# Another order of the pieces of the recurrent layers on three engines, and buffers cleared by ScalarE instead of GpSimd

## The chip, the cores and the metric

One core of a Trainium2 chip runs the whole program. The metric is device time in microseconds (us), the median of several runs; one further execution was profiled.

## The reference

The input x (4 batches, 512 tokens, 512 channels) passes through three recurrent layers and then one cross-attention layer with 16 heads over a context of 1024 tokens. What is computed in a recurrent layer, cut to its core:

```
xn = layer_norm(x);  sx = xn shifted by one token - xn
x5 = xn + sx * (stack + tanh((xn + sx*maa_x) @ w1) @ w2)      # five mixed streams k w v r g
w = exp(-exp(time_decay + tanh(x5.w @ td1) @ td2))            # decay
r, k, v = x5.r @ Wr.T, x5.k @ Wk.T, x5.v @ Wv.T;  g = silu(x5.g @ Wg.T)
for each token: a = k v^T;  out = r (u*a + s);  s = a + w*s   # per head, 32 heads of 16
x = x + (group_norm(out) * g) @ Wo.T
xn2 = layer_norm(x);  x = x + sigmoid(xr2 @ Wfr.T) * (square(relu(xk2 @ Wfk.T)) @ Wfv.T)
```

## The kernel before

The work of a layer is cut into 8 units (4 batches, 2 halves of 256 tokens), so there are 24 units in three layers. They run as a software pipeline: step s (from -1 to 25) works on four units at once, and the code names them `n = s + 1`, `b = s`, `c = s - 1` and `e = s - 2`. From step 2 to step 22 all four are there; steps -1 to 1 fill the pipeline and steps 23 to 25 empty it.

- Unit n: the first norm (`norm_a`: column sums s1, mean m1, square sums s2, inverse i1), the shift, then `lora` (w1), `lora_three` (w2 for streams w, v, k, in halves 0 and 1), `lora_two` (w2 for r, g), `decay_in`/`decay_out`, and the big projections `stream` v, k, r, g, two halves each (v0, v1, ...). VectorE makes the mixed streams: `mixing` adds the stack to a w2 tile and multiplies (L1506, two instructions for a stream and half), `mixed` adds xn (L1512).
- Unit b: the recurrence in leaves of 8 tokens. VectorE forms products of k and r in three levels (`level1`, `level2`, `level4`), TensorE sums them over the heads (`products` P0a to P4d), VectorE multiplies by v and adds up (`values`, `gather`, `own_values`). Keys and values are turned by token (`values_by_token` VT0, VT1; `keys_by_token` KT0, KT1), `updates` make the state updates of each leaf (tiles U00 to U13), ScalarE copies them into the scan's input (`update`), VectorE scans (`scan`, L1607, once for each pair of channel blocks, 0 and 1), ScalarE turns the states (`states_turned` t0 to t3), VectorE lays them out in blocks (`blocks`, L1624), TensorE applies them (`own_outputs`, `outputs`), and the group norm follows (`group_mean`, `group_square`, `group_variance`, `group_scale`, `normed_back`, `group_affine`, `gated`).
- Unit c: `out_product` (wo0, wo1), `residual`, the second norm (`norm_c`).
- Unit e: the feed-forward products fr0, fr1, fk0, fk1, fv0, fv1 (`feed`), and `unit_out`.

The order of the pieces on TensorE, ScalarE and VectorE is written out by hand, one loop over s for each engine, and each engine takes its pieces strictly in that order; semaphores keep them apart. Nothing else decides the order. Matmul results go through four rings of PSUM banks: a_ring (3 banks, unit n), b_ring (2 banks, the P, VT, KT, U and N tiles of unit b), o_ring (1 bank, O0 and O1), c_ring (2 banks, units c and e). A tile may be filled when the tile one round earlier in its ring has been emptied by ScalarE or VectorE. So the lists of tiles (`A_TILES`, `B_TILES`, `C_TILES`) fix which tile waits for which, and the lists of steps (`LEAF_DVE`, `STATE_ACT`, `STATE_DVE`) fix the counts of the semaphores; they must follow the order of the loops.

GpSimd's queue loads the eight weight matrices of a step (1 MB each) in turn into three slots; each load waits for the last product that read the matrix three turns before. SyncE's queue loads x, stores x and moves the values into a sparse layout (`load_vm`: four transfers of 64 KB for each pair, after VT1 and after U03).

At the start SyncE issues x, five small tables (the last of them the attention's `gate`) and the small weights. GpSimd makes masks, issues three weight loads and clears three buffers (`v_m`, `rz`, `d_in`), whose first use is in step 0. ScalarE waits for all five small tables, takes the tanh of `gate` (L1062), and only then copies the first norm's column sums (L1071). VectorE waits for three of the tables. The attention afterwards is not touched by the change.

Of the kernel before, what the change touches and what calls it, by code (L numbers as in the profile page):

```python
# [13 lines left out]
P = 128  # L14
# [28 lines left out]
NSLOT = 3  # L43
# [49 lines left out]
def other_tiles():  # L93
# [6 lines left out]
    for n in range(HEADS + LAG + 1):  # L100
        tiles += [(n // HPT - 1, "out", "dve")] if n % HPT == HPT - 1 and n >= HPT else []
        tiles += [(n - LAG, "t", "dve")] if 0 <= n - LAG < HEADS else []
        for b, name in beside(n):
# [6 lines left out]
           ("w2w1", "dve"), ("w2v1", "dve"), ("w2k1", "dve"), ("td1", "act"), ("td2_0", "act"), ("td2_1", "act"), ("v0", "act"), ("w2r0",  # L110
           "dve"), ("w2g0", "dve"), ("v1", "act"), ("w2r1", "dve"), ("w2g1", "dve"), ("k0", "act"), ("k1", "act"), ("r0", "act"), ("r1",
           "act"), ("g0", "act"), ("g1", "act")]
B_TILES = [("VT0", "act"), ("VT1", "act"), ("P0a", "dve"), ("P0b", "dve"), ("P1", "dve"), ("P2a", "dve"), ("P2b", "dve"), ("P4a", "dve"),
           ("P4b", "dve"), ("P4c", "dve"), ("P4d", "dve"), ("KT0", "act"), ("KT1", "act"), ("U00", "act"), ("U01", "act"), ("U02", "act"),
# [3 lines left out]
C_TILES = [(2, "fr0", "act"), (2, "fk0", "act"), (2, "fr1", "act"), (1, "wo0", "dve"), (2, "fk1", "act"), (1, "wo1", "dve"), (1, "s1",  # L118
# [131 lines left out]
def build(nc, a):  # L250
    ctx = ExitStack()
    with ctx:
# [342 lines left out]
        def _(pe):  # L595
# [321 lines left out]
            for s in range(-1, ITS + 2):  # L917
# [4 lines left out]
                if 0 < n and has_n:  # L922
                    norm_a(n, "s1")
                if has_b:
                    values_by_token(b)
                if has_e:
                    feed(e, "fk", 0)
# [3 lines left out]
                if 0 < n and has_n:  # L931
                    norm_a(n, "m1")
                if has_b:
                    products(b, "P1")
                    products(b, "P2a")
# [5 lines left out]
                if has_b:  # L941
                    products(b, "P2b")
                if 0 < n and has_n:
                    norm_a(n, "s2")
                if has_c:
                    out_product(c, 0)
                if 0 < n and has_n:
                    norm_a(n, "i1")
                if has_e:
# [1032 lines left out]
```

## Time and profile before

| | us |
|---|---|
| median of 3 runs (lowest, highest) | 3427.61 (3419.62, 3432.42) |
| the profiled execution | 3429.59 |
| its span, first to last instruction | 3427.8 |
| mean granted TensorE clock, as a share of 2.4 GHz | 0.983 |

In the rows below PE is TensorE, PEld its weight load, DVE VectorE, ACT ScalarE, POOL GpSimd, SP SyncE. L719 is line 719 of the kernel. A duration of a matmul is modelled, so a matmul's end can lie a little past the start of the next one. In a timeline the brackets at the end give the idle time of the engine in front of the row, and what ended it.

### The profile page before, as it was taken

The numbers are of one execution on the slowest core, as the hardware profiler recorded it, in microseconds if no ns is written. First come the engines' busy times: TensorE is split into PE (matmuls) and PEld (weight loads), VectorE is DVE, ScalarE is ACT, GpSimd is POOL, SyncE is SP. The second block draws the span as 40 slices with busy tenths as digits, with TensorE's granted clock in tenths as the row PEclk, the third lists the DMA queues.
The fourth block names the chain that finished last, engine by engine and source line by source line (L and its number), as shares of the span: only waits on it lengthen the run. The fifth ranks groups of instructions, "written<-read, shape, count | busy, mean of one in ns | idle before, by whom it ended". The sixth has DMA issues, their size and how long they took to land.

```text
span 3427.8 us, 77273 instructions
## 1 busy us (share of the span) xinstructions
PE 3237.9 (94%) x33008; PEld 2413.7 (70%) x33008; DVE 2647.3 (77%) x3721; ACT 1881.6 (55%) x3107; POOL 233.3 (7%) x460
## 2 busy tenths in 40 slices
PE   5889999999999999999999999998799899998998
PEld 4567777777777777777777777776566566665666
DVE  3888888988888888888888888886447566566566
ACT  2455555655555556555555565554345656556555
POOL 1000000000000000000000000000011010010110
PEclk9899999999999999999999999999899999999999
DMA  3123233233332332333323323324234223133221
GB/s 111 57 74 112 101 109 122 94 125 109 111 113 99 110 122 94 110 124 112 112 105 105 121 95 110 110 106 148 71 98 113 50 66 110 38 87 101 57 67 52
DMA packets 91923, 336.80 MB, mean 98 GB/s; under 512 B 16704, under 2 KB 37824, under 8 KB 65600
## 3 DMA queue, kind: packets, MB, share of 16 engines
q0 software_dynamic: 39936, 234.91, 20.9%
q1 hardware_dynamic: 51216, 93.68, 8.6%
q8 instruction: 264, 4.33, 0.5%
q10 hardware_dynamic: 432, 3.28, 0.2%
q14 instruction: 75, 0.61, 0.1%
HBM read 252.11 MB, written 16.78 MB: 78 GB/s over the span
## 4 chain that ended last, share of the span: by engine, by line
PE 61%; DVE 28%; ACT 7%; issue 3%; DMA 0%; SPq 0%; ACTq 0%; DVEq 0%
PE psum L719 25%; DVE rw L1624 7%; DVE rw L1607 6%; PE psum L728 5%; DVE rw L1506 5%; PE psum L894 5%; PE psum L912 4%; PE psum L864 3%; PE psum L854 3%; PE psum L884 3%; DVE rw L1512 3%; ACT rw L1201 2%; DVE psum L1714 2%; PE psum L674 2%; PE psum L869 2%
## 5 line engine op out<-in xcount | busy, mean ns | idle before, releaser
L719 PE MATMUL psum<-rw 128*128 128x256 f32 x6144 | 1408.4, 385 | 21.6 <-ACT rw L1142 9.3
L719 PEld LDWEIGHTS psum<-rw 128*128 128x128 f32 x6144 | 1151.7, 191 | 225.9 <-issue 56.3
L1624 DVE TENSOR_TENSOR rw<-rw 128x2048 f32<-128x2048 f32 x192 | 432.6, 2284 | 3.7 <-ACT rw L1201 2.5
L1714 DVE CUSTOM_DVE_ANT_0 psum<-psum,mem 128x1024 f32<-128x1024 f32 x256 | 313.5, 1225 | 85.5 <-PE psum L884 85.2
L1275 ACT ACTIVATE rest<-psum,mem 128x1024 f32<-128x1024 f32 x256 | 285.0, 1113 | 80.1 <-DVE mem L1714 78.5
L1506 DVE SCALAR_TENSOR_TENSOR rw<-psum,rw 128x256 f32<-128x256 f32 x480 | 196.7, 477 | 102.4 <-PE psum L674 50.7
L894 PE MATMUL psum<-ident,rest 128*128 128x128 f32 x2048 | 271.0, 276 | 0.2 <-ACT mem L1268 0.2
L894 PEld LDWEIGHTS psum<-ident,rest 128*128 128x128 f32 x2048 | 236.6, 142 | 38.7 <-issue 13.3
L1901 POOL DMA_DIRECT2D rw<-big_dram x192 | 101.5, 529 | 2369.0 <-PE psum L719 2357.3
L884 PE MATMUL psum<-side 128*128 128x512 f32 x512 | 212.3, 496 | 23.0 <-ACT rest L1275 20.7
L1268 ACT ACTIVATE mem<-psum 128x512 f32<-128x512 f32 x256 | 151.9, 594 | 146.4 <-PE psum L894 146.4
L1184 ACT ACTIVATE rw<-psum 128x512 f32<-128x512 f32 x192 | 197.2, 1134 | 52.2 <-PE psum L769 52.1
L1607 DVE TENSOR_TENSOR_SCAN rw<-rw 128x2112 f32<-128x2112 f32 x48 | 218.3, 4549 | 9.0 <-ACT rw L1184 9.0
L728 PE MATMUL psum<-rw 128*128 128x512 f32 x432 | 211.3, 608 | 8.6 <-DVE rw L1584 5.6
L793 PE MATMUL psum<-rw 128*32 128x128 f32 x6144 | 197.5, 278 | 9.1 <-DVE rw L1624 5.4
L1719 DVE COPY mem<-psum 128x512 f32<-128x512 f32 x256 | 175.8, 687 | 37.8 <-PE psum L894 37.8
L793 PEld LDWEIGHTS psum<-rw 128*32 128x32 f32 x6144 | 162.9, 111 | 44.3 <-issue 35.4
L1201 ACT ACTIVATE rw<-rw 128x1024 f32<-128x1024 f32 x96 | 190.0, 2034 | 0.0
L1594 DVE TENSOR_TENSOR rw<-psum,rw 128x512 f32<-128x512 f32 x168 | 115.7, 689 | 89.6 <-PE psum L728 89.6
L1916 POOL DMA_DIRECT2D side<-mem x256 | 123.3, 490 | 741.4 <-DVE mem L1690 622.4
L1218 ACT ACTIVATE rw<-psum,rw 128x256 f32<-128x256 f32 x96 | 48.9, 559 | 190.6 <-PE psum L804 190.6
L1080 ACT ACTIVATE rw<-rw 128x256 f32<-128x256 f32 x192 | 99.7, 589 | 95.0 <-DVE rw L1456 95.0
(151 smaller groups left out, 4539.6 us busy)
## 6 DMA issues: line engine op xcount, KB each, us to landing
rw<-big_dram POOLq DMA_DIRECT2D x192, 1024.0 KB, 5.1
side<-mem POOLq DMA_DIRECT2D x256, 128.0 KB, 4.1
rw<-xs_dram SPq DMA_DIRECT2D x32, 512.0 KB, 3.3
side<-mem SPq DMA_DIRECT2D x256, 64.0 KB, 2.0
rw<-rw SPq DMA_DIRECT2D x192, 64.0 KB, 1.9
xs_dram<-rw SPq DMA_DIRECT2D x24, 512.0 KB, 2.6
rw<-x_dram SPq DMA_DIRECT2D x16, 512.0 KB, 3.5
mem<-xs_dram SPq DMA_DIRECT2D x16, 512.0 KB, 4.4
```

The costliest lines, as they stand in the source:

```text
L719: last = mm(t[:, o * TC:(o + 1) * TC], big[:, k, P * m:P * m + P], src[:, k, 0:TC], start=k == 0, stop=k == KT - 1, skip_group_check=True)
L728: b_ring.fill(mm(t, blk, src, start=True, stop=True), it, name)
L793: last = mm(t[32 * q:32 * q + 32, o, s, :], rz[:, k, c, 32 * m:32 * m + 32], s_bd[:, half, NM * i + m, :], start=False, stop=c == 3, skip_ ...
L884: last = mm(t[:, sh, :], q_side[group % 2][:, h, P * q:P * q + P].bitcast(F32R), k_side[group % 2][:, h, sh * 512:sh * 512 + 512].bitcast( ...
L894: last = nc.tensor.transpose(tokens(t, o), tokens(probs[:, n % HPT, :], first + o), ident[:])
L1184: b_ring.empty(f(to, t, ACT.Copy), it, f"U{pair}{q}")
L1201: state_act.inc(f(to, s_in[:, k % 2, :, 0:NC], ACT.Copy), it, f"t{k}")
L1275: s_ring.empty(f(probs[:, n % HPT, :].rearrange("p (a s) -> p a s", a=2), s_ring.bank(n, "s"), ACT.Exp, scale=-1.0, bias=mx[:, n % 8:n % 8 ...
L1506: last = stt(to[:, m, :], t[:, o * TC:(o + 1) * TC], par(layer, MAAS, KT * FAN[s] + m), sxa[:, m, :], ALU.add, ALU.mult)
L1607: state_dve.inc(nc.vector.tensor_tensor_scan(s_flat, d_flat, s_flat, 0.0, ALU.mult, ALU.add), it, f"scan{pair}")
L1624: state_dve.inc(tt(s_bd[:, half, :, :].rearrange("p c (h j) -> p c h j", h=4), own, place, ALU.mult), it, f"b{k}{half}")
L1714: maxima.inc(nc.vector.tensor_tensor_reduce(t, t, mbias.rearrange("p (a s) -> p a s", a=2), 1.0, 3.4e38, ALU.add, ALU.min, accum_out=mx[:, ...
```

## The change

The loops of the three engines get another order, the lists of tiles and steps follow, and the clearing at the start moves. On TensorE: fk0 and P0a, P0b come ahead of s1 of unit n; VT0, VT1 come after fr1; P4a comes after wo0; KT0, KT1 come after wo1, ahead of fk1, P4b and `lora`; `own_outputs(b, 0)` comes after fv1 and not between `updates(b, 0, 0)` and `lora_three(n, 1)`; v0 comes ahead of `updates(b, 1, 0)` and `decay_out`; `outputs(b, 0, *)` come together ahead of v1, and `lora_two(n, 0)` behind v1; k0, k1, r0 are issued in one run; `normed_back(b, 0)` comes after g0, g1. On VectorE `own_values` comes ahead of `level2`, scan 0 ahead of `mixed` v, scan 1 behind `group_mean(b, 0)` and the second half of `mixing` for r and g, `group_scale` 0 and 1 stand together, and `mixed` k goes behind the first four blocks. On ScalarE `spread_queries` goes between KT0 and KT1, the four updates of pair 0 stand together, and `scan_inputs(b, 1)` goes ahead of v0. The clearing of `v_m`, `rz` and (now only its first column) `d_in`, and gate's tanh, go to ScalarE behind the first norm; ScalarE's wait for the five tables goes in front of its `xa` instructions, and VectorE waits for five tables and not three.

Cut to its core (the lists of steps and `A_TILES` follow the loops; in the loops the `if` lines around the calls are left out):

```diff
-B_TILES = [("VT0", "act"), ("VT1", "act"), ("P0a", "dve"), ("P0b", "dve"), ("P1", "dve"), ("P2a", "dve"), ("P2b", "dve"), ("P4a", "dve"),
-("P4b", "dve"), ("P4c", "dve"), ("P4d", "dve"), ("KT0", "act"), ("KT1", "act"), ("U00", "act"), ("U01", "act"), ("U02", "act"),
+B_TILES = [("P0a", "dve"), ("P0b", "dve"), ("P1", "dve"), ("P2a", "dve"), ("VT0", "act"), ("VT1", "act"), ("P2b", "dve"), ("P4a", "dve"),
+("KT0", "act"), ("KT1", "act"), ("P4b", "dve"), ("P4c", "dve"), ("P4d", "dve"), ("U00", "act"), ("U01", "act"), ("U02", "act"),
...
-C_TILES = [(2, "fr0", "act"), (2, "fk0", "act"), (2, "fr1", "act"), (1, "wo0", "dve"), (2, "fk1", "act"), (1, "wo1", "dve"), (1, "s1",
+C_TILES = [(2, "fr0", "act"), (2, "fk0", "act"), (2, "fr1", "act"), (1, "wo0", "dve"), (1, "wo1", "dve"), (2, "fk1", "act"), (1, "s1",
...
   feed(e, "fr", 0)
-  norm_a(n, "s1")
-  values_by_token(b)
   feed(e, "fk", 0)
   products(b, "P0a")
   products(b, "P0b")
+  norm_a(n, "s1")
+  products(b, "P1")
   norm_a(n, "m1")
-  products(b, "P1")
   products(b, "P2a")
   feed(e, "fr", 1)
...
-  products(b, "P2b")
+  values_by_token(b)
   norm_a(n, "s2")
+  products(b, "P2b")
   out_product(c, 0)
+  products(b, "P4a")
   norm_a(n, "i1")
+  out_product(c, 1)
+  keys_by_token(b)
   feed(e, "fk", 1)
-  out_product(c, 1)
-  products(b, "P4a")
   products(b, "P4b")
   lora(n)
   products(b, "P4c")
   products(b, "P4d")
-  keys_by_token(b)
   lora_three(n, 0)
   updates(b, 0, 0)
-  own_outputs(b, 0)
   norm_c(c, "s1")
...
   decay_in(n)
   feed(e, "fv", 1)
-  decay_out(n)
-  updates(b, 1, 0)
+  own_outputs(b, 0)
   stream(n, "v", 0)
...
+  updates(b, 1, 0)
+  decay_out(n)
   outputs(b, 0, 0)
+  outputs(b, 0, 1)
+  stream(n, "v", 1)
   lora_two(n, 0)
-  stream(n, "v", 1)
-  outputs(b, 0, 1)
-  updates(b, 1, 1)
   norm_c(c, "s2")
...
-  lora_two(n, 1)
   outputs(b, 1, 0)
   outputs(b, 1, 1)
-  stream(n, "k", 0)
-  stream(n, "k", 1)
+  updates(b, 1, 1)
+  lora_two(n, 1)
   own_outputs(b, 1)
-  stream(n, "r", 0)
   norm_c(c, "i1")
...
+  stream(n, "k", 0)
+  stream(n, "k", 1)
+  stream(n, "r", 0)
   outputs(b, 2, 0)
   outputs(b, 2, 1)
...
   outputs(b, 3, 1)
...
-  normed_back(b, 0)
   stream(n, "g", 0)
   stream(n, "g", 1)
+  normed_back(b, 0)
   normed_back(b, 1)
...
-act.wait_ge(start_loaded, 16 * 5)
-f(gate[:, 1:2], gate[:, 0:1], ACT.Tanh).then_inc(gate_ready, 1)
...
   act.wait_ge(tiles.full, tiles.full_at(it, name))
...
-for n in ("s1", "sq", "s2", "xa"):
+for n in ("s1", "sq", "s2"):
   norm_a(0, n)
+act.wait_ge(start_loaded, 16 * 5)
+norm_a(0, "xa")
+def cleared(t):
+  f(t, ones[:, 0:1].broadcast_to((P, t.shape[1])), ACT.Copy, scale=0.0).then_inc(zeroed, 1)
+f(gate[:, 1:2], gate[:, 0:1], ACT.Tanh).then_inc(gate_ready, 1)
+cleared(part_of("v_m"))
+cleared(part_of("rz"))
+f(d_in[:, :, :, 0:1], ones[:, 0:64].rearrange("p (k j o) -> p k j o", k=2, o=1), ACT.Copy, scale=0.0).then_inc(zeroed, 1)
...
   feed(e, "fr", 0)
+  norm_a(n, "s1")
+  feed(e, "fk", 0)
+  norm_a(n, "sq")
   by_token(b, "VT0", v_t)
   by_token(b, "VT1", v_t)
-  norm_a(n, "s1")
-  norm_a(n, "sq")
-  feed(e, "fk", 0)
   norm_a(n, "s2")
...
   norm_a(n, "xa")
+  by_token(b, "KT0", k_t)
+  spread_queries(b)
+  by_token(b, "KT1", k_t)
   feed(e, "fk", 1)
+  scan_inputs(b, 0)
   lora(n)
-  by_token(b, "KT0", k_t)
-  by_token(b, "KT1", k_t)
-  scan_inputs(b, 0)
   update(b, 0, 0)
   update(b, 0, 1)
+  update(b, 0, 2)
+  update(b, 0, 3)
   norm_c(c, "s1")
...
-  update(b, 0, 2)
-  update(b, 0, 3)
   decay_in(n)
-  spread_queries(b)
   carry(b, 0)
   states_turned(b, 0)
   states_turned(b, 1)
+  scan_inputs(b, 1)
+  stream(n, "v", 0)
+  update(b, 1, 0)
   decay_out(n)
-  stream(n, "v", 0)
-  scan_inputs(b, 1)
-  update(b, 1, 0)
-  update(b, 1, 1)
   norm_c(c, "sq")
...
+  update(b, 1, 1)
+  norm_c(c, "s2")
...
   stream(n, "v", 1)
...
   update(b, 1, 3)
...
-  norm_c(c, "s2")
...
+  stream(n, "k", 0)
   carry(b, 1)
   states_turned(b, 2)
-  stream(n, "k", 0)
   states_turned(b, 3)
...
   group_square(b, 0)
   stream(n, "k", 1)
-  stream(n, "r", 0)
-  group_deviation(b, 0)
   norm_c(c, "xa")
...
-  group_affine(b, 0)
+  stream(n, "r", 0)
+  group_deviation(b, 0)
+  stream(n, "r", 1)
   group_square(b, 1)
   group_deviation(b, 1)
...
+  group_affine(b, 0)
   group_affine(b, 1)
...
-  stream(n, "r", 1)
   stream(n, "g", 0)
   stream(n, "g", 1)
...
-dve.wait_ge(start_loaded, 16 * 3)
+dve.wait_ge(start_loaded, 16 * 5)
...
   dve.wait_ge(tiles.full, tiles.full_at(it, name))
...
   level1(b)
+  own_values(b)
   level2(b)
-  own_values(b)
+  norm_a(n, "m1")
   values(b, "P1", 0, 1, 0)
   values(b, "P2a", 1, 2, 0)
-  norm_a(n, "m1")
-  gather(b, "P1", "o1", 0, 1)
   level4(b)
-  values(b, "P2b", 0, 2, 1)
   norm_a(n, "rc")
+  gather(b, "P1", "o1", 0, 1)
...
   residual(c, 0)
+  values(b, "P2b", 0, 2, 1)
   norm_a(n, "xn")
   gather(b, "P2a", "o2a", 1, 2)
+  values(b, "P4a", 1, 4, 0)
+  gather(b, "P2b", "o2b", 0, 2)
   norm_a(n, "sx")
   norm_a(n, "lm")
-  values(b, "P4a", 1, 4, 0)
-  gather(b, "P2b", "o2b", 0, 2)
-  gather(b, "P4a", "o4a", 1, 4)
   values(b, "P4b", 0, 4, 1)
-  gather(b, "P4b", "o4b", 0, 4)
   residual(c, 1)
+  gather(b, "P4a", "o4a", 1, 4)
+  gather(b, "P4b", "o4b", 0, 4)
   values(b, "P4c", 1, 4, 2)
   values(b, "P4d", 0, 4, 3)
+  mixing(n, "wvk", 0)
   gather(b, "P4c", "o4c", 1, 4)
   gather(b, "P4d", "o4d", 0, 4)
-  mixing(n, "wvk", 0)
   mixing(n, "wvk", 1)
   mixed(n, "w")
+  scan(b, 0)
   mixed(n, "v")
-  scan(b, 0)
-  mixed(n, "k")
   unit_out(e, 0)
-  blocks(b, 0, 0)
   unit_out(e, 1)
...
+  blocks(b, 0, 0)
   blocks(b, 0, 1)
-  blocks(b, 1, 0)
   norm_c(c, "m1")
-  mixing(n, "rg", 0)
+  blocks(b, 1, 0)
   blocks(b, 1, 1)
...
-  mixing(n, "rg", 1)
-  scan(b, 1)
-  group_mean(b, 0)
+  mixed(n, "k")
+  mixing(n, "rg", 0)
   norm_c(c, "rc")
+  group_mean(b, 0)
+  mixing(n, "rg", 1)
+  scan(b, 1)
   mixed(n, "r")
+  norm_c(c, "xn")
   blocks(b, 2, 0)
   blocks(b, 2, 1)
-  group_variance(b, 0)
-  norm_c(c, "xn")
   blocks(b, 3, 0)
   blocks(b, 3, 1)
-  group_scale(b, 0)
+  group_variance(b, 0)
   mixed(n, "g")
...
   norm_c(c, "sx")
   group_variance(b, 1)
-  gated(b, 0)
+  group_scale(b, 0)
   group_scale(b, 1)
...
   norm_c(c, "mix")
+  gated(b, 0)
   gated(b, 1)
...
-  nc.gpsimd.memset(part_of("v_m"), 0.0).then_inc(zeroed, 1)
-  nc.gpsimd.memset(part_of("rz"), 0.0).then_inc(zeroed, 1)
-  nc.gpsimd.memset(part_of("d_in"), 0.0).then_inc(zeroed, 1)
```

## Rows read from the trace of the kernel before

**Rows 1.** Page: busy us (share of the span) and instructions of each engine

```profile
PE 3237.9 (94%) x33008; PEld 2413.7 (70%) x33008; DVE 2647.3 (77%) x3721; ACT 1881.6 (55%) x3107; POOL 233.3 (7%) x460
```

**Rows 2.** Table by stretches: start:end, length, busy us (count), granted clock, DMA

```profile
150.00:244.39 94.39, 81.94 (x962) 61.08 (x958) 78.26 (x101) 47.84 (x74) 2.64 (x5) 0.93 0.22 76
1125.86:1223.62 97.76, 95.99 (x1058) 74.64 (x1054) 85.32 (x113) 55.62 (x89) 4.22 (x8) 1.00 0.31 109
```

**Rows 3.** TensorE's timeline, one full step: start, us, what, count, [idle before]

```profile
1146.09 7.17 PE L719 MATMUL psum<-rw 128*128 128x256 f32 x32 [0.25 <-DVE rw L1512]
...
1157.66 1.09 PE L742 MATMUL psum<-ident,rw 128*128 128x128 f32 x8
...
1189.52 1.43 PE L742 MATMUL psum<-ident,rw 128*128 128x128 f32 x8
1190.88 1.14 PE L674 MATMUL psum<-rw 32*128 32x256 f32 x12
1191.95 1.16 PE L769 MATMUL psum<-rw 32*32 32x128 f32 x64
1193.03 0.66 PE L779 MATMUL psum<-ident,rw 128*128 128x128 f32 x4
1193.62 0.64 PE L612 MATMUL psum<-rw,ones 128*32 128x256 f32 x8
1194.73 1.14 PE L674 MATMUL psum<-rw 32*128 32x256 f32 x12 [0.47 <-DVE rw L1506]
...
1212.84 0.45 PE L684 MATMUL psum<-rw 32*128 32x256 f32 x1 [0.29 <-ACT rw L1124]
...
1214.41 3.69 PE L719 MATMUL psum<-rw 128*128 128x256 f32 x16 [0.44 <-ACT rw L1142]
```

**Rows 4.** VectorE's timeline in the same step

```profile
1133.30 4.48 DVE L1624 TENSOR_TENSOR rw<-rw 128x2048 f32<-128x2048 f32 x2
...
1192.14 2.44 DVE L1506 SCALAR_TENSOR_TENSOR rw<-psum,rw 128x256 f32<-128x256 f32 x6 [0.51 <-PE psum L674]
...
1198.22 2.35 DVE L1512 TENSOR_TENSOR rw<-rw 128x1024 f32<-128x1024 f32 x2
1200.49 4.55 DVE L1607 TENSOR_TENSOR_SCAN rw<-rw 128x2112 f32<-128x2112 f32 x1
```

**Rows 5.** ScalarE's timeline in the same step

```profile
1205.30 3.91 ACT L1201 ACTIVATE rw<-rw 128x1024 f32<-128x1024 f32 x2
1209.23 1.28 ACT L1124 ACT_TABLE_LOAD   x1
1210.53 2.17 ACT L1124 ACTIVATE rw<-psum,rw 128x128 f32<-128x128 f32 x8
```

**Rows 6.** All engines' timeline at the start

```profile
3.04 8.25 DVE L1440 COPY rw<-rw 128x128 f32<-128x128 f32 x1
...
13.99 1.28 ACT L1062 ACT_TABLE_LOAD   x1 [13.99 <-DMA gate<-gate_dram]
...
17.15 1.22 DVE L1450 TENSOR_TENSOR rw<-rw,psum 128x1024 f32<-128x1024 f32 x1 [5.85 <-PE psum L635]
...
26.46 0.19 ACT L1088 ACTIVATE rw<-rw 128x4 f32<-128x4 f32 x1
...
34.85 0.38 ACT L1110 ACTIVATE rw<-psum 128x256 f32<-128x256 f32 x1 [6.90 <-PE psum L662]
```

**Rows 7.** TensorE's timeline, in steps -1, 0 and 24

```profile
61.47 0.45 PE L684 MATMUL psum<-rw 32*128 32x256 f32 x1 [1.90 <-DVE rw L1506]
...
128.51 1.97 PE L698 MATMUL psum<-rw 128*64 128x128 f32 x16 [2.54 <-DVE rw L1512]
...
2468.00 0.64 PE L612 MATMUL psum<-rw,ones 128*32 128x256 f32 x8 [0.78 <-DVE rw L1659]
```

**Rows 8.** Groups by line: count, busy us, mean ns, idle before

```profile
L1238 ACT ACTIVATE mem<-mem 128x2048 f32<-128x2048 f32 x8 | 14.9, 1905 | 1.3 <-DVE mem L1673 1.3
```

**Rows 9.** Page, DMA issues: count, KB each, median us to landing

```profile
rw<-big_dram POOLq DMA_DIRECT2D x192, 1024.0 KB, 5.1
```

More of the change, by code:

```diff
@@ L931, in _ @@
                 if 0 < n and has_n:
+                    norm_a(n, "s1")
+                if has_b:
+                    products(b, "P1")
+                if 0 < n and has_n:
                     norm_a(n, "m1")
                 if has_b:
-                    products(b, "P1")
                     products(b, "P2a")
@@ L953, in _ @@
                 if has_b:
-                    products(b, "P4a")
+                    keys_by_token(b)
+                if has_e:
+                    feed(e, "fk", 1)
+                if has_b:
                     products(b, "P4b")
@@ L1005, in _ @@
                     batch_tile(0, "v2")
+                if has_b:
+                    outputs(b, 1, 0)
+                    outputs(b, 1, 1)
+                    updates(b, 1, 1)
                 if has_n:
@@ L1008, in _ @@
                 if has_b:
-                    outputs(b, 1, 0)
-                    outputs(b, 1, 1)
-                if has_n:
-                    stream(n, "k", 0)
-                    stream(n, "k", 1)
-                if has_b:
                     own_outputs(b, 1)
-                if has_n:
-                    stream(n, "r", 0)
                 if has_c:
@@ L1311, in _ @@
                     feed(e, "fr", 0)
+                if 0 < n and has_n:
+                    norm_a(n, "s1")
+                if has_e:
+                    feed(e, "fk", 0)
+                if 0 < n and has_n:
+                    norm_a(n, "sq")
                 if has_b:
@@ L1363, in _ @@
                     after(0, "v1")
+                if has_b:
+                    update(b, 1, 1)
+                if has_c:
+                    norm_c(c, "s2")
+                if s == ITS:
+                    after(0, "v2")
                 if has_n:
@@ L1370, in _ @@
                     square(0, 0)
-                if has_c:
-                    norm_c(c, "s2")
-                if s == ITS:
-                    after(0, "v2")
+                if has_n:
+                    stream(n, "k", 0)
                 if has_b:
@@ L1750, in _ @@
                     level1(b)
+                    own_values(b)
                     level2(b)
-                    own_values(b)
-                    values(b, "P1", 0, 1, 0)
-                    values(b, "P2a", 1, 2, 0)
                 if 0 < n and has_n:
@@ L1757, in _ @@
                 if has_b:
-                    gather(b, "P1", "o1", 0, 1)
+                    values(b, "P1", 0, 1, 0)
+                    values(b, "P2a", 1, 2, 0)
                     level4(b)
-                    values(b, "P2b", 0, 2, 1)
                 if 0 < n and has_n:
                     norm_a(n, "rc")
+                if has_b:
+                    gather(b, "P1", "o1", 0, 1)
                 if s == ITS:
@@ L1767, in _ @@
                     residual(c, 0)
+                if has_b:
+                    values(b, "P2b", 0, 2, 1)
                 if 0 < n and has_n:
@@ L1788, in _ @@
                 if has_n:
-                    mixing(n, "wvk", 0)
                     mixing(n, "wvk", 1)
                     mixed(n, "w")
-                    mixed(n, "v")
                 if has_b:
@@ L1795, in _ @@
                 if has_n:
-                    mixed(n, "k")
+                    mixed(n, "v")
                 if has_e:
                     unit_out(e, 0)
-                if has_b:
-                    blocks(b, 0, 0)
-                if has_e:
                     unit_out(e, 1)
@@ L1817, in _ @@
                 if has_n:
+                    mixed(n, "k")
+                    mixing(n, "rg", 0)
+                if has_c:
+                    norm_c(c, "rc")
+                if has_b:
+                    group_mean(b, 0)
+                if has_n:
                     mixing(n, "rg", 1)
```

48 lines of the change are left out of this document (21 added, 27 removed).

## The prediction

> **What bounds the kernel now.** I read the page's shares first: TensorE is busy for 94% of the span, VectorE for 77%, ScalarE for 55% [rows 1]. The table by stretches then shows where that average is made: in a full step of 97.76 us TensorE has 95.99 us of matmuls in flight and its clock is at the full 2.4 GHz, VectorE is busy for 85.3 us; in the filling stretch before it TensorE stands still for 12.4 us of 94.4 [rows 2]. So in the 21 full steps (2 to 22) TensorE sets the time, and an order can only give back what TensorE waits for. TensorE's timeline of one such step names those waits [rows 3]: 0.25 before g0 for VectorE's `mixed` g, 0.47 before lora_three 1 for the six `mixing` instructions that empty the three w2 tiles, 0.29 before lora_two 0 for ScalarE's exponentials, 0.44 before v1 for ScalarE's copy of v0; together 1.45 of the 1.77 us. One more is hidden in a merged row: the four transposes each of KT0 and KT1 take 1.43 us from 1189.52, those of VT0 and VT1 1.09, because KT waits for VectorE's products of P4c and P4d. And a modelled end lies past the next start (1190.88 + 1.14 = 1192.02, the next row starts at 1191.95), so each of these five waits is some 0.07 us longer than marked. Sum: 1.77 + 0.34 + 0.35 = 2.5 us at most, 1.77 at least. I take 2.4.
>
> **The change in a full step.** It removes and adds no instruction here; it is all order. I followed the three new orders by hand through one step, with durations from start to start in the step's timelines, and asked at each piece whether what it waits for is done.
> - The five waits. KT0 and KT1 now stand behind wo1, some 4 us after VectorE has finished with keys and tiles: no wait. v1 and lora_two 0 now come behind both halves of `outputs(b, 0)`, when ScalarE has emptied v0 and td2 for 2 to 3 us: no wait. g0 comes 0.4 us after `mixed` g: no wait, but close.
> - lora_three 1 is the exception. From its first half's start, the earliest start is set by VectorE: 1194.73 - 1190.88 = 3.85 us [rows 3], with the 2.44 us of `mixing` inside [rows 4]. Under it lay updates (1.08), own_outputs (1193.62 - 1193.03 = 0.59) and the column sums. own_outputs is taken out, so the wait grows from 0.47 to 1.06.
> - A new chain runs beside k0, k1, r0: lora_two 1 ends, then 0.15 of latency, four `mixing` (two thirds of 2.44 = 1.63), scan 1 (4.48), `mixed` r and the second norm's `xn` (about 1.2 each; ScalarE's copy and turning of the states, about 2.2, runs beside them), two `blocks` (4.48): 13.1 us [rows 4]. TensorE has own_outputs and i1 (0.6 each), k0 and k1 (7.17), r0 (3.6) and the first half of outputs 2 (1.0): 12.9 [rows 3]. The second half of outputs 2 waits 0.2.
> - Covers that are just enough: v0 needs `mixed` v, which now stands behind scan 0: six `mixing`, `mixed` w, scan, `mixed` v = 2.44 + 1.2 + 4.5 + 1.2 = 9.3 us after lora_three 1, against updates, fv0, decay_in, fv1, own_outputs (1.08 + 3.65 + 1.0 + 3.65 + 0.6 = 10.0). r0 has 0.9 to spare on `mixed` r. The two-bank ring of the P tiles, now with VT and KT in its midst, leaves 0.3 to 0.9 us at VT0, P2b and the first updates.
> - N0 and N1 behind g0, g1 put g's drain, the Silu and Sigmoid table loads and fr0's drain behind them on ScalarE; VectorE's `level1` starts some 0.5 us later against fr0. P0a, its first user, stands behind fk0 now, so 3 us remain.
> - Queues. GpSimd's load of Wv waits for the end of fk1, which wo1 and KT now precede, and the next load stands behind it; a matrix lands 5.1 us after issue [rows 9] and Wv has 20 us. SyncE's `load_vm` waits for VT1, which is later by the length of three feeds, but wo0, wo1, fk1 and lora still lie before the first updates. Priced at nothing; if a matrix came late, its product would wait by as much.
>
> So 2.4 - 1.06 - 0.2, less 0.1 for waits that I may have missed: **1.0 us a step, 21 us over 21 steps**. Bounds: 2.4 if neither new wait appears (50 us), and 1.77 - 1.5 = 0.3 (6 us).
>
> **The start.** ScalarE's first work waits for `gate` until 13.99, then loads a table and takes the tanh, and VectorE's m1 begins at 17.15 [rows 6]. Now the column sums and their copy are done before `gate` lands, and VectorE, which waits for all five tables, starts m1 at about 13.95: 3.2 us earlier. The constant copy on VectorE (8.25 us, ending as GpSimd's clearing ends) may fall to some 0.2 or stay; if it stays, TensorE starts at 11.35 as before, m1 is ready at about 14.1, and 3.0 remain. ScalarE now does the clearing after 26.65 (26.46 + 0.19), and its next work is at 34.85: 8.2 us of room, moved as one by 3.2. The table load takes 1.28, the tanh 0.2, 2048 columns 1.9 [rows 8], 4096 columns 3.8, d_in's first column 0.3: 7.5. It fits, by 0.7; without that cover each us would delay lora's tanh.
>
> **Filling and emptying.** In step -1 v1 precedes both lora_two pieces, so that most of the wait of 1.90 [rows 7] goes: -2 us (0 to -2.5). Steps 0 and 1 have no fv0, fv1. There the old order ran decay_out and an update in the shadow of VectorE's scan, behind a wait of 2.54 [rows 7]; now v0 itself waits for scan 0 and `mixed` v, and own_outputs, update and decay_out (0.6 + 1.1 + 1.1) fall behind it. I price this at +3 a step, less 1 for the shorter way from `level1` to lora (the norm's m1 no longer behind two `values`): +4 in all (0 to +8). Emptying: wo1 ahead of fk1 ends the wait of 0.78 before the second norm's sums [rows 7], and the P4 and KT waits of step 23 shrink by as much or more: -2 (0 to -4).
>
> **Sum.** -21 - 3.2 - 2 + 4 - 2 = -24.2. The profiled execution took 3429.6, so 3405.4; the median is 2.0 lower, so **3403 us**, 0.7% faster. Half a percent, 17 us, is about what a measurement of this kernel can tell from no change: its three runs lie 13 us apart.
>
> **The rivals.**
> 1. *Waits change places* (within 0.5%): one of the close covers fails, most likely v0 behind scan 0, if ScalarE's updates come late. A loss of 0.7 to 1 us in each step leaves 3418 to 3424. For it: covers of 0.2 to 0.7 us on latencies of 0.1. Against it: each has come out positive.
> 2. *The chain of scan 1 decides* (slower). It starts only when lora_two 1 is done, and scan 1, states, blocks and outputs 2 follow without a gap. It is already 0.2 us longer than TensorE's cover, so every further us is paid in every step. It ends the gain at 1.2 us longer than I find, and at 2 us longer the kernel is slower by 0.5%; at 2.5 us, 3429.6 + 21 x 1.3 - 3.2 = 3454, by the median 3452. Its likeliest source is ScalarE, which works without a pause from scan 0 to the last update (about 18 us of the 21 there are). Against it: that leaves 2.7 us.
> 3. *A table switch costs more than its row.* The loads of Exp and Sqrt stand in ScalarE's line in front of the second norm's squares, which are ready 0.9 us before TensorE wants them. If each switch cost 1.4 us more, TensorE would wait 0.5 there in each step: 10 us less gain, 3413, within 0.5%. The row shows 1.30 from the load's start (1209.23) to the first exponential (1210.53) and no pause behind it [rows 5], so a small chance. It is the Trainium skill's rule, "ScalarE: Activation LUTs", section "What ACT_TABLE_LOAD costs": about 1283 ns and 1380 ns of drain for every switch. The trace agrees with the first number and shows no drain.
> 4. *All waits go* (faster than forecast): lora_three 1 finds VectorE early, the chain fits: 2.4 x 21 + 3.2 = 54 us, by the median 3374.
>
> **Chances.** The forecast 0.50; rival 1 0.21 and rival 3 0.04, together the same; rival 2 0.13; rival 4 0.12. Faster by over 0.5%: 0.62; within: 0.25; slower: 0.13. The range goes from between forecast and rival 4 (3380; half of rival 4 left out) to the edge of rival 1 and beyond no change (3430; rival 2 left out), about 2 in 10 outside. The forecast's own range is 3388 to 3414.
>
> **What would show it.** A full step of 96.8 us (95.5 if rival 4, over 98 if rival 2); in TensorE's rows about 1.06 before the second lora_three, none before KT, v1, lora_two and g0, 0.2 before the second half of outputs 2 with VectorE's L1624 as releaser; m1 at 14 us; the filling steps 0 and 1 longer by about 2 us each. It would be wrong if v0, r0 or updates had waits on VectorE or ScalarE, or if TensorE's pieces themselves took longer in the new neighbourhood.

## The result, and the profile after

The changed kernel took 3411.97 us (median of ten runs, 3402.09 to 3419.59), the kernel before 3425.74 beside it: ratio 0.996, 95% interval 0.9944 to 0.9975. That is 13.8 us or 0.4%: the time lies in the range, 9 us above the forecast, and just inside "within 0.5%", where the forecast stood outside it. In a second comparison (the first experiment) it was 0.9937 (0.9925 to 0.995). The profiled execution took 3402.09, the shortest of its ten; that of before, 3429.59, is long for its kernel. So the two traces lie 27.4 us apart (spans 3427.8 and 3400.4), twice as far as the medians.

The page after: TensorE, VectorE and ScalarE have the work they had [rows 1]; GpSimd has lost three instructions, ScalarE has three more.

```profile
PE 3218.8 (95%) x33008; PEld 2420.9 (71%) x33008; DVE 2642.1 (78%) x3721; ACT 1895.0 (56%) x3110; POOL 226.1 (7%) x457
```

**Where the 27.4 us lie.** I use two marks that both traces have: the last product of `lora_two(n, 1)` in a step, and the attention's first scores (L884).

| stretch | before | after | difference | forecast |
|---|---|---|---|---|
| start and step -1 | to 62.19 | to 55.84 | -6.35 | -5.2 |
| steps 0 and 1 | to 242.23 | to 240.88 | +5.0 | +4 |
| the 21 full steps | 2056.06 | 2044.81 | -11.25 | -21 |
| emptying, to the first scores | 219.94 | 210.85 | -9.1 | -2 |
| attention | 909.57 | 903.86 | -5.7 | 0 |

**The waits of a full step.** The view of waits over 20 full steps (first scan of step 2 to that of step 22) names who waited for whom, us in total, times and the longest. Before:

```profile
PE psum L674 <- DVE rw L1506: 9.5, 20, 0.5
PE psum L719 <- ACT rw L1142: 8.8, 20, 0.4
PE psum L719 <- DVE rw L1512: 7.8, 18, 0.5
PE psum L684 <- ACT rw L1124: 5.9, 20, 0.3
PE psum L793 <- issue: 3.7, 2, 2.0
PE psum L719 <- issue: 0.3, 2, 0.2
```

After:

```profile
PE psum L674 <- DVE rw L1520: 21.2, 20, 1.1
PE psum L684 <- issue: 5.3, 2, 2.8
PE psum L624 <- issue: 4.4, 7, 1.1
PE psum L793 <- DVE rw L1638: 3.0, 11, 0.3
```

Before, the four marked waits are there, 32.0 us in 20 steps. After, those for ScalarE and for `mixed` g are gone, the one at the second lora_three is 1.06 in each step, and a wait for `blocks` (L1638) stands at the second half of outputs 2, some 0.27 in every second step: 24.2 us in all. What the forecast did not have is the "issue" rows: time in which TensorE waits for its own instructions, 9.7 us where it was 4.0.

**A quiet step and the whole.** Step 11 of after, which nothing disturbs, beside the same step before (table by stretches: start:end, length, then busy us of PE, PEld, DVE, ACT and POOL, granted clock, DMA share, GB/s):

```profile
1200.49:1298.26 97.77, 95.95 (x1055) 74.68 (x1054) 85.33 (x113) 55.59 (x88) 4.23 (x8) 1.00 0.30 109
```
```profile
1191.49:1287.73 96.24, 94.91 (x1056) 74.83 (x1055) 85.39 (x113) 55.96 (x88) 4.22 (x8) 1.00 0.32 111
```

A quiet step is 1.53 us shorter: 0.49 is idle time, 1.04 is "busy" time that was waiting all along, inside merged rows and behind modelled ends (in the groups by line, VT and KT together go from 2.4 to 2.1, N0 and N1, which I had not seen, from 1.3 to 1.0). 20 such steps would give 30.6 us, more than forecast. The same 20 steps as a whole:

```profile
319.02:2277.30 1958.28, 1919.12 (x21081) 1493.59 (x21080) 1706.79 (x2222) 1111.75 (x1760) 84.47 (x160) 1.00 0.31 110
```
```profile
314.75:2262.60 1947.85, 1913.92 (x21082) 1507.94 (x21081) 1709.63 (x2222) 1118.67 (x1760) 84.30 (x160) 0.99 0.31 110
```

Only 10.4 us are left, and the granted clock is 0.99. So 20 us went in steps that were not quiet.

**The clock.** In windows of 0.85 us through the whole span, the trace of before has the full 2.4 GHz in each of these 20 steps. After has six falls to 1.2 GHz, of 3.4 or 6.8 us each, 30.6 us together. One of them in TensorE's timeline (start, us, what, count, [idle before]) and in the table by stretches:

```profile
500.24 1.15 PE L769 MATMUL psum<-rw 32*32 32x128 f32 x64
501.32 0.64 PE L612 MATMUL psum<-rw,ones 128*32 128x256 f32 x8
503.02 1.88 PE L674 MATMUL psum<-rw 32*128 32x256 f32 x12 [1.06 <-DVE rw L1520]
504.83 1.96 PE L769 MATMUL psum<-rw 32*32 32x128 f32 x64
```
```profile
495.00:501.90 6.90, 6.90 (x99) 3.30 (x97) 4.22 (x9) 2.40 (x6) 0.00 (x0) 1.00 0.71 291
503.60:509.80 6.20, 6.20 (x82) 4.59 (x78) 5.10 (x9) 2.25 (x3) 0.00 (x0) 0.50 0.10 34
510.40:516.00 5.60, 5.60 (x38) 4.61 (x37) 5.50 (x4) 2.75 (x4) 0.00 (x0) 1.00 0.00 0
```

TensorE stands still for 1.06 us in the midst of small products, and from 503.3 on it gets 1.2 GHz until 510.1: the twelve products of lora_three take 1.88 where the quiet step's take 1.14, the updates 1.96 for 1.15. Four of the six falls begin within 2.5 us behind this wait, two behind an issue gap:

```profile
1796.14 1.15 PE L769 MATMUL psum<-rw 32*32 32x128 f32 x64
1800.14 0.63 PE L684 MATMUL psum<-rw 32*128 32x256 f32 x1 [2.85 <-issue]
```

**The attention** has the same instructions and takes 5.7 us less; the falls in it sum to 6.8 us after and 20.4 before. No piece of the change is there. Over the traces of all runs here its length goes with the falls: 903.8 to 903.9 us in the three with 6.8 us of falls, 906.3 to 907.2 in the five with 13.7, 907.9 and 908.1 in the two with 17.1, 909.3 and 909.6 in the two with 20.4.

**The start.** The constant copy [rows 6] takes 0.23 us, m1 begins at 13.11 and ends its wait with `gate`; ScalarE's clearing fits in front of lora's tanh:

```profile
3.05 0.23 DVE L1454 COPY rw<-rw 128x128 f32<-128x128 f32 x1
...
13.11 1.22 DVE L1464 TENSOR_TENSOR rw<-rw,psum 128x1024 f32<-128x1024 f32 x1 [9.83 <-DMA gate<-gate_dram]
```
```profile
22.68 1.28 ACT L1310 ACT_TABLE_LOAD   x1
...
24.09 5.40 ACT L1307 ACTIVATE rw<-ones 128x2048 f32<-128x2048 f32 x2
29.39 0.30 ACT L1313 ACTIVATE rw<-ones 128x64 f32<-128x64 f32 x1
31.04 0.38 ACT L1108 ACTIVATE rw<-psum 128x256 f32<-128x256 f32 x1 [1.35 <-PE psum L662]
```

In step 0, v0 waits for `mixed` v behind scan 0, as forecast:

```profile
125.17 6.70 PE L719 MATMUL psum<-rw 128*128 128x256 f32 x16 [2.56 <-DVE rw L1526]
```

### The profile page after: what moved, and what is told of

Read it like the earlier page. It is cut to its first block, busy times and chain, and to the rows that moved or that the text cites. A ratio compares the mean times of both kernels' runs of the same rounds, so it can differ in the third digit from the quotient of the medians.

```text
span 3400.4 us, 77273 instructions
## 1 busy us (share of the span) xinstructions
PE 3218.8 (95%) x33008; PEld 2420.9 (71%) x33008; DVE 2642.1 (78%) x3721; ACT 1895.0 (56%) x3110; POOL 226.1 (7%) x457
## 4 chain that ended last, share of the span: by engine, by line
PE 82%; DVE 12%; ACT 3%; issue 2%; DMA 0%; SPq 0%; ACTq 0%; DVEq 0%
PE psum L719 36%; PE psum L728 6%; PE psum L894 5%; PE psum L793 5%; PE psum L912 4%; PE psum L864 3%; PE psum L854 3%; PE psum L884 3%; PE psum L769 2%; DVE rw L1638 2%; DVE rw L1520 2%; DVE rw L1621 2%; DVE psum L1728 2%; PE psum L869 2%; PE psum L674 2%
## 5 line engine op out<-in xcount | busy, mean ns | idle before, releaser
L1638 DVE TENSOR_TENSOR rw<-rw 128x2048 f32<-128x2048 f32 x192 | 429.9, 2286 | 25.9 <-PE psum L793 16.2
L1182 ACT ACTIVATE rw<-psum 128x512 f32<-128x512 f32 x192 | 200.7, 1126 | 175.4 <-PE psum L769 175.4
L884 PE MATMUL psum<-side 128*128 128x512 f32 x512 | 211.8, 495 | 23.1 <-ACT rest L1273 20.7
L728 PE MATMUL psum<-rw 128*128 128x512 f32 x432 | 225.2, 622 | 8.0 <-DVE rw L1554 5.8
L1140 ACT ACTIVATE rw<-psum 128x512 f32<-128x512 f32 x192 | 110.5, 588 | 138.8 <-PE psum L719 138.5
```

The lines of the kernel that those rows point to most:

```text
L728: b_ring.fill(mm(t, blk, src, start=True, stop=True), it, name)
L884: last = mm(t[:, sh, :], q_side[group % 2][:, h, P * q:P * q + P].bitcast(F32R), k_side[group % 2][:, h, sh * 512:sh * 512 + 512].bitcast( ...
L1182: b_ring.empty(f(to, t, ACT.Copy), it, f"U{pair}{q}")
L1638: state_dve.inc(tt(s_bd[:, half, :, :].rearrange("p c (h j) -> p c h j", h=4), own, place, ALU.mult), it, f"b{k}{half}")
```

## The experiments

The first theory was that the stand-still in front of the second lora_three costs the clock; the first rival, that the clock falls by chance or because TensorE is busier. Ratios are to the kernel before, run beside each; "falls" and "quiet step" are of the 20 full steps of the profiled execution, as above.

**The changed kernel once more** (no edit).

> The changed kernel once more, with another profiled execution. In the first one the full steps without a disturbance took 96.24 us (97.77 before), but TensorE's granted clock fell to half six times between 490 and 1810 us, for 3.4 to 6.8 us each: four times within 2.5 us behind the wait of 1.06 us in front of the second lora_three, twice behind a gap of 2.4 to 2.9 us in TensorE's own instruction stream. That execution was the fastest of ten (3402). Theory: the fall follows the wait, so it is there in any execution, and a slower execution has more of it: if this one takes 3412, some 10 us more than the first, the stretches at half clock add up to some 20 us more than the 31 of the first, most of them again behind the wait of 1.06. Rival: the falls are chance events; then they lie at any place of a step, and a slower execution is slower for something else (weights that come late, longer steps).

Measured: 3404.94 us, ratio 0.9937 (0.9925 to 0.995); the profiled execution took some 4 us more than the first (span 3404.8). It has ten falls, 44.2 us together, where the first has 30.6; seven begin within 2.5 us behind the wait of 1.06, three behind or beside an issue gap. The 20 steps took 1954.31 us, 6.5 more than in the first execution: the issue gaps sum to 2.0 more (11.7 for 9.7), and the 13.6 us more at half clock cost at most 6.8. So the same kernel's steps differ by how often the clock falls and by its gaps, and the falls have two places in a step, not any.

The rows of the first table, read in this execution, show what of them repeats: start and step -1 end at 56.3, steps 0 and 1 take 180.2, the 21 full steps 2052.8, the emptying 211.7, the attention 903.9. Start, emptying and attention repeat. The +5.0 of steps 0 and 1 does not (180.0 before), and the full steps gain only 3.3 us here, where they gained 11.3.

**Filler under the wait.**

> The changed kernel with one and a half more rounds of the second norm's column sums (12 matmuls of 128x256, the same sums written again), which lie where TensorE waits in front of the second lora_three. No value changes. Theory: the wait falls from 1.06 to some 0.1 us and no full step becomes shorter by itself (96.2 us), but the clock no longer falls behind the second lora_three; only falls behind gaps in the instruction stream are left. The median falls from 3412 to some 3395 to 3402. Rival (the clock falls by itself, since TensorE is busier than before): as many falls as in the changed kernel, median 3412 or a little above. A small uncertainty for both: 12 more instructions in each step move the places where TensorE's instruction stream has its gaps.

```diff
+  if tiles is c_ring:
+      column_sums(t, src)
+      for k in range(2):
+          mm(t[32 * k:32 * k + 32, 0:TC], ones[:, 0:32], src[:, k, 0:TC], start=True, stop=True, skip_group_check=True)
   tiles.fill(column_sums(t, src), it, "s1")
```

Waits of TensorE from 310 to 2280 us, which is the full steps and a little at both ends, as in the views of this kind below (lora_three is L678 here):

```profile
PE psum L773 <- issue: 5.4, 2, 2.7
PE psum L624 <- issue: 4.5, 6, 1.0
PE psum L678 <- DVE rw L1524: 4.4, 21, 0.2
PE psum L797 <- DVE rw L1642: 3.0, 11, 0.3
PE psum L689 <- issue: 1.9, 1, 1.9
```

The wait is 0.21, a quiet step 96.24 as before, and not one fall begins behind the second lora_three. Three are left, 17.0 us, each at an issue gap of 1.9 to 2.7. The cause of four of the six falls is thereby the stand-still itself: the order is the same, and TensorE is busier, not less. Over the traces of the changed kernel and of those made from it, it comes out the same way: with the wait of 1.06 there are 14 falls behind it in 60 steps (the changed kernel twice, and the one with a shorter run of small products below), without it none in 100 (the filler, the two with real work there, and the two with both cures). The 20 steps took 1943.60 us, 4.3 and 10.7 less than in the two executions of the changed kernel. The median did not show it, and the forecast of 3395 to 3402 missed: 3406.79, ratio 0.9939 (0.9925 to 0.9952), 1.9 us more than the kernel without filler beside it. Issue gaps of over 1.9 us went from two to three, and in the profiled execution more of the clock fell in the filling (68.2 us before step 2, 61.4 and 51.1 in the two of the changed kernel); what the other executions had isn't in the trace.

**The wait lengthened in the kernel before.**

> The kernel before with one part of the change: the own outputs of the first pair come behind the second half of fv, and no longer between the first updates and the second lora_three. No instruction is added. Theory: the wait in front of the second lora_three grows from 0.47 to 1.06 us, a full step from 97.77 to 98.4, and the clock, which was full in all full steps before, now falls in some of them behind that wait. 21 x 0.6 = 12.6 and 10 to 25 for the clock: 3425.7 + 23 to 38 = 3448 to 3463. Rival (the falls have nothing to do with the wait): 97.77 to 98.4 a step, no falls, 3426 to 3438.

```diff
   updates(b, 0, 0)
-  own_outputs(b, 0)
...
   feed(e, "fv", 1)
+  own_outputs(b, 0)
   decay_out(n)
```

```profile
709.97 0.64 PE L612 MATMUL psum<-rw,ones 128*32 128x256 f32 x8
711.67 1.14 PE L674 MATMUL psum<-rw 32*128 32x256 f32 x12 [1.06 <-DVE rw L1507]
712.74 1.15 PE L769 MATMUL psum<-rw 32*32 32x128 f32 x64
713.82 5.38 PE L719 MATMUL psum<-rw 128*128 128x256 f32 x16
```
```profile
713.60:716.40 2.80, 2.80 (x27) 2.15 (x9) 2.80 (x7) 2.04 (x2) 0.00 (x0) 0.53 0.09 29
717.60:722.00 4.40, 4.40 (x33) 3.56 (x32) 4.40 (x2) 1.73 (x5) 0.00 (x0) 1.00 0.04 15
```

3442.69, ratio 1.0053 (1.004 to 1.0065): this one move of four transposes makes the kernel 16.6 us slower. The wait is 1.06 as worked out, and 13 falls (47.6 us) stand behind it where before had none. The forecast of 3448 to 3463 was still too high: a quiet step stays at 97.77, not 98.4. The 0.6 us that are lost at lora_three come back later, since own_outputs now lies in front of v1 and lora_two, whose waits for ScalarE fall from 14.7 us in 20 steps to 2.7. A step with a fall takes 99.0, 1.25 more; 13 of them are 16 us. The first of them, of 6.8 us, costs more, and the 20 steps as a whole are 17.5 us longer. So the whole loss is the clock's.

**The start alone.**

> The kernel before with the start alone changed: the clearing of the buffers and the tanh of gate go to ScalarE behind the first norm, ScalarE's and VectorE's waits for the tables as in the change. All orders as before. Theory: VectorE's m1 starts at some 13.1 us (17.15 before), the clearing fits under TensorE and VectorE, and all that follows is earlier by some 4 us: 3421.7. Rival: the first weights or the second unit's x set the start of the steps, the gain is hidden: 3425.7. A second rival: ScalarE's clearing holds up lora's tanh, 3427 to 3430.

```diff
-act.wait_ge(start_loaded, 16 * 5)
-f(gate[:, 1:2], gate[:, 0:1], ACT.Tanh).then_inc(gate_ready, 1)
...
-for n in ("s1", "sq", "s2", "xa"):
+for n in ("s1", "sq", "s2"):
     norm_a(0, n)
+act.wait_ge(start_loaded, 16 * 5)
+norm_a(0, "xa")
+f(gate[:, 1:2], gate[:, 0:1], ACT.Tanh).then_inc(gate_ready, 1)
+cleared(part_of("v_m"))
+cleared(part_of("rz"))
...
-dve.wait_ge(start_loaded, 16 * 3)
+dve.wait_ge(start_loaded, 16 * 5)
...
-nc.gpsimd.memset(part_of("v_m"), 0.0).then_inc(zeroed, 1)
-nc.gpsimd.memset(part_of("rz"), 0.0).then_inc(zeroed, 1)
-nc.gpsimd.memset(part_of("d_in"), 0.0).then_inc(zeroed, 1)
```

3423.05, ratio 0.9991 (0.9982 to 1.0), 3.0 us: `gate` landed later in its profiled execution, m1 began at 14.55, 2.6 us earlier than before. The term of -3.2 fits, but the interval runs from no gain to some 6 us, so it does not rule out the first rival, that the gain is hidden. In the trace step -1 ends 3.4 us earlier (58.8 for 62.2), and the first scan of step 2 comes 1.2 earlier (317.80 for 319.02).

**Real work under the wait.**

> The changed kernel with the last quarter of the second half of fk (two of eight products, 0.93 us) put behind the first updates, under the wait in front of the second lora_three; ScalarE empties it behind the second of its updates. It is work taken from a stretch where VectorE waits for TensorE. Theory (this wait costs its own length and the clock behind it): wait 1.06 to some 0.13, a quiet full step from 96.24 to 95.3, no fall of the clock behind the second lora_three; 21 x 0.93 = 20 and some 7 to 10 for the clock, so some 28 us under the changed kernel, about 3380. Rival: another cover fails (fv waits for ScalarE's relu and square, or lora_three for lora's tanh), 95.8 to 96.2 a step, 3390 to 3402.

`feed_part` issues the products of a `feed` from the first to the second number of its last argument, of eight:

```diff
-  feed(e, "fk", 1)
+  feed_part(e, "fk", 1, (0, 6))
...
   updates(b, 0, 0)
+  feed_part(e, "fk", 1, (6, 8))
   norm_c(c, "s1")
   lora_three(n, 1)
```

```profile
PE psum L769 <- issue: 5.6, 2, 3.0
PE psum L624 <- issue: 3.4, 5, 1.0
PE psum L793 <- DVE rw L1656: 3.3, 12, 0.3
PE psum L684 <- issue: 1.9, 1, 1.9
PE psum L779 <- issue: 1.4, 1, 1.4
```

3380.99, ratio 0.9869 (0.9851 to 0.9887), as the theory had it (3380), and clear of the changed kernel's 0.996 and 0.9937. No wait at lora_three stands in the view any more, a quiet step is 95.37, and the four falls left begin at issue gaps.

**Other work under the same wait.**

> The changed kernel with the first quarter of fv's first half (0.93 us) put ahead of the second lora_three, under the same wait, and the first updates of the second pair ahead of v0, so that v0 does not come early. This work comes out of the stretch between the second lora_three and the second half of outputs 2, in which VectorE works almost without a pause. Theory: that stretch is set by VectorE, so the 0.93 us come back as a longer wait in front of the second half of outputs 2 (0.28 to some 1.1), and a quiet step stays at 96.2; but the wait no longer lies between small products, so the clock falls less often: 3395 to 3405. Rival: TensorE sets that stretch, 95.3 a step, about 3380.

```diff
+feed_part(e, "fv", 0, (0, 2))
 lora_three(n, 1)
 updates(b, 0, 1)
-feed(e, "fv", 0)
+feed_part(e, "fv", 0, (2, 8))
...
 own_outputs(b, 0)
+updates(b, 1, 0)
 stream(n, "v", 0)
 norm_c(c, "m1")
-updates(b, 1, 0)
 decay_out(n)
```

3389.2, ratio 0.9901 (0.9884 to 0.9919), between theory and rival. A quiet step is 95.81: it gains 0.43 of the 0.93 us, neither nothing, as the theory had it, nor all. What is lost again is not where I had put it: the wait at outputs 2 did not grow (3.1 us in 11 steps, longest 0.3). From start to start, the rest of fv's first half is 0.86 shorter. Of this 0.24 goes into the merged row of outputs 0, 64 products that take 2.12 us and 1.88 in the changed kernel (VectorE's `blocks` coming no earlier would do this; it wasn't tested), and 0.10 each into the rows of own_outputs and v0, which have other neighbours now (0.53 for 0.43, 3.56 for 3.46). No fall begins behind lora_three; the four that are left (20.4 us) lie at issue gaps.

**KT alone in the kernel before.**

> The kernel before with one part of the change: KT0 and KT1 come behind wo1 (ahead of P4a, in the list of tiles and on ScalarE too), no longer behind P4d. Theory: the wait that was hidden in the merged row of KT's transposes (0.34 us a step) goes, 97.77 to 97.4, 7 us: 3419. Rival: what follows KT waits for VectorE in its place (lora_three for its tiles, updates), 97.8, 3426.

```diff
+  keys_by_token(b)
   products(b, "P4a")
...
   products(b, "P4d")
-  keys_by_token(b)
   lora_three(n, 0)
```

```profile
1195.31 1.96 PE L728 MATMUL psum<-rw 128*128 128x512 f32 x4 [0.34 <-ACT rw L1146]
...
1207.38 1.14 PE L674 MATMUL psum<-rw 32*128 32x256 f32 x12 [1.16 <-DVE rw L1507]
```

3441.79, ratio 1.005 (1.0037 to 1.0064): slower by 16 us, against both expectations. KT's merged row is shorter as the theory said (2.1 for 2.4), but P4a now waits 0.34 for ScalarE's copy of KT, and the second lora_three waits 1.16 where it waited 0.47: KT had stood in front of it while VectorE worked. A quiet step is 98.62, and five falls (17 us) came with the longer wait. In the full change VectorE's last two `gather` stand behind the first `mixing`, wo1 and fk1 have moved too, and the wait is 1.06: the pieces' gains don't add up, the wait in front of VectorE's next result is shared by all of them. In the two traces the 21 full steps lose 24.6 us, more than the medians show; the emptying, whose falls sum to 23.9 us for 44.3, is 9.6 shorter.

**A shorter run of small products.**

> The changed kernel with the own outputs of the second pair and the spreading of the second norm's deviation (36 small products) behind k0 and no longer ahead of it. Question: the gaps in TensorE's own instruction stream, of which the changed kernel has ten of 0.2 to 2.9 us at one place of a step, in the run of small products between v1 and k0. Theory: the run uses up its instructions faster than the next ones arrive, so a shorter run has fewer and smaller gaps: those of 0.4 to 1.0 us at the spreading (seven of ten) go, those at lora_two stay or shrink, and 5 us come back: about 3400. Rival: the gaps belong to the instruction count, then as many of the same length lie elsewhere and the time stays, 3405 to 3412.

```diff
+  stream(n, "k", 0)
   own_outputs(b, 1)
   norm_c(c, "i1")
-  stream(n, "k", 0)
   stream(n, "k", 1)
```

```profile
PE psum L674 <- DVE rw L1521: 21.2, 20, 1.1
PE psum L684 <- issue: 5.5, 2, 3.1
PE psum L793 <- DVE rw L1639: 3.6, 16, 0.2
PE psum L719 <- issue: 0.2, 1, 0.2
```

3400.43, ratio 0.9927 (0.9912 to 0.9941): as forecast, though the changed kernel's own 0.9937 is too close to tell the two apart by time. The seven gaps at the spreading (L624) are gone, and one of 0.2 us came in their place; the two at lora_two stay, with a fall of 6.8 us each, and three falls of 3.4 us lie behind the wait of 1.06. So a gap belongs to the run of small products, not to the count of instructions. What TensorE waits for there is its instruction queue: in the changed kernel a transfer of it lies within the microsecond from 1797 and one in that from 1801, around the gap that ends at 1800.14 (the view of DMA queues in each of the two: packets, MB, share of 16 engines):

```profile
q8 instruction: 1, 0.02, 5.5%
```
```profile
q8 instruction: 1, 0.02, 5.6%
```

That alone could be chance, as there are 169 such transfers of 16 KiB in the 20 steps, for some 42,000 matmuls and weight loads, one every 11.6 us. But each of the nine issue gaps of the changed kernel, and each in the traces of all other runs here, ends 2.2 to 2.9 us behind the start of such a transfer.

The Trainium skill says on the page "Runtime: NRT & Kernel Launch", section "Instruction fetch mechanics", that instructions come in blocks of 16 KiB while the engine executes the ones before, and that crossing a boundary is mostly hidden. Most are hidden here too (nine gaps for 169 transfers); in a run of small products they show, as gaps of up to 3.1 us.

**Both cures, and the filling steps.**

> The changed kernel with both cures: the last quarter of fk under the wait in front of the second lora_three, and the second pair's own outputs and the spreading of the second norm's deviation behind k0. Theory (two separate losses, the wait with the clock behind it and the gaps in the instruction stream): a quiet step of 95.37 us, no fall of the clock behind the second lora_three, the gaps of 0.4 to 1.0 us gone and two or three of 2.4 to 3.1 us left; 3381 less some 8: about 3373. Rival: the gaps only move (with fewer waits more of them at lora_two and the updates), 3380.

> The same, and in steps 0 and 1 the first updates of the second pair ahead of v0 (in the later steps behind it, as before). Theory: in steps 0 and 1 v0 waits 2.56 us for VectorE's mixed v, which stands behind scan 0; 1.1 us of updates lie under that wait, so each of the two steps is 1.1 us shorter, and a fall of the clock behind that wait may go with it: 2 to 5 us under the kernel with both cures. Rival: what TensorE gains there it waits for later in the same step, since VectorE or ScalarE sets the filling steps: no difference.

```diff
   own_outputs(b, 0)
+  if has_b and not has_e:
+      updates(b, 1, 0)
   stream(n, "v", 0)
...
-  updates(b, 1, 0)
+  if has_b and has_e:
+      updates(b, 1, 0)
```

With both cures 3377.19, ratio 0.985 (0.9837 to 0.9864), between theory (3373) and rival (3380): a quiet step of 95.37, the small gaps gone, but four issue gaps of 1.2 to 2.8 us left, two of them at the updates, each with a fall. With the third edit 3371.72, ratio 0.9833 (0.9819 to 0.9846), 1.7% faster than the kernel before. The wait in front of v0 is 0.68 in step 0 (3.10 in the kernel with both cures) and 1.31 in step 1 (2.56), and steps 0 and 1 together are 3.5 us shorter (187.0 for 190.5). The medians lie 5.5 us apart, but the two intervals overlap, and the falls in these steps differ too; that the third edit pays is likely, not shown.

## Why the prediction was right and where it was wrong

The time lies in the stated range, but not by the stated sum: the quiet steps gave half as much again as forecast, the clock and the issue gaps took two thirds of that back, and start, emptying and attention gave more than their terms. That these errors left a time in the range is in part luck.

- **The waits of a full step: right in place and in length.** 1.06 in front of the second lora_three in every full step, a wait at the second half of outputs 2 by `blocks`, 0.27 in every second step (forecast 0.2 in each), none before KT, v1, lora_two 0 and g0. No close cover failed in a full step: not v0's, not r0's, not the ring of P tiles.
- **Their sum: too small.** A quiet step gains 1.53 us, not 1.0. I had read 0.25 at g0 from a step where it was short; it is 0.46 in 15 of the steps. And N0, N1's row held a hidden wait, as KT's did. The term "2.4 less 1.06, 0.2 and 0.1" should have been some 2.7 less 1.06 and 0.14.
- **The step that failed: a wait was priced at its own length.** I let the wait at lora_three grow from 0.47 to 1.06 and charged 0.59. The wait came as worked out; that TensorE runs on at full speed behind it was taken for granted. The filler and the lengthened wait in the kernel before show that behind 1.06 us among small products the granted clock falls to half in some of the steps; the latter by itself makes a kernel slower by 16.6 us. With the issue gaps, which I had not priced either, it took back 20 us of 30.6 in the first trace. This is why the time lies between the forecast and rival 1, though no close cover failed.
- **Rival 2 (scan 1's chain)** did not decide: its wait is 0.28 at most. **Rival 3 (the table switch)** did not show: a quiet step has no wait at the second norm's squares. It named two loads in front of these squares; only that of Exp is there (Sqrt's starts at 1210.52 in the quiet step, behind the squares, which end at 1209.48), and its 0.5 was worked out for one. **Rival 4** did not come: a quiet step's gain of 1.53 is nearer to the forecast's 1.0 than to its 2.4, and the wait at lora_three is there in each.
- **The start**: -3.2 forecast, 3.0 alone, with an interval that reaches to none. The clearing took 7.0 us, with the table load and gate's tanh (22.68 to 29.69), for the estimated 7.5, and lora's tanh still came 1.35 after it.
- **Filling**: step -1 about as forecast (-6.35 with the start). Steps 0 and 1 lose 5.0 in the first execution, where +4 was forecast, and 0.1 in the second. The wait that was given as the reason is there in both (v0 waits 2.56 behind scan 0 in each of the two steps), but what the steps lose by it is not shown: that the first execution met the +4 is luck.
- **Emptying**: 9.1 us and not 2. The falls in this stretch sum to 34.1 us after and 44.3 before, which is up to 5.1 of the 9.1. The run with KT alone moved, which has the old order otherwise, takes 210.4 here with 23.9 us of falls, so the clock alone can make as much; what is left for the order, some 4, wasn't tried by itself.
- **The attention's 5.7 us** were outside any forecast and are the clock's. They belong to the two executions that were profiled rather than to the change, and are part of why the medians lie closer than the traces.

## What to carry to other kernels

Where TensorE sets the time, a wait is dear by what stands around it: a microsecond between small products can cost half the clock for some microseconds more, so look at the granted clock by steps in fine windows and fill such a wait with work from a stretch where the other engine is waiting. Judge a reorder by the steps that nothing disturbs and by the disturbed ones apart, as one average hides a gain and a loss of the same size. Don't add up the gains of single moves, since one that is good in company can be a loss alone.

## What the runs showed of the hardware

- The clock falls only in some of the steps that have the same wait: 4 and 7 of 20 in two executions of one kernel, 13 of 20 in the kernel before with the lengthened wait. Executions of one kernel differ by that. Why it falls in one such step and not in the next stays open.
- TensorE's gaps for its own instructions come at every second step or so at one place, some 25 us behind scan 0, in all orders tried; each ends 2.2 to 2.9 us behind the start of a transfer of its instruction queue. In the kernel before two of 2.0 and 1.74 us made their steps 1.5 and 1.3 us longer and brought no fall, in the changed kernel those of 2.42 and 2.85 brought a fall of the clock with them.
- VectorE's copy of 128x128 took 8.25 us beside GpSimd's clearing and 0.23 without it.
